# Four layers of a transformer on one core: the norm's pieces re-placed in the loops' tails, filler transposes on TensorE, and a re-ordered gate

## The diff under test

- `begin`: TensorE transposes the identity 36 times before its first work; ScalarE calls a root once at the start; the rows of groups 0 and 1 are normalised on VectorE; the gate's weights are loaded and transposed here.
- Loop tails: sums and squares of the first of the three groups go into the last steps with scores; its transposes stand after the last value products, those of the other two after the last output product, in other banks; the roundings and remainders of these two go to the next block. The normalised rows have three buffers.
- `middle`: those two roundings and remainders stand between the first gates; a product waits for the reader of its own bank half alone.
- `mixture`: rows of group 15 on VectorE, two roundings here, 10 filler transposes before the last transposes and 20 after the last logits. The gate picks its first expert from the shifted logits beside the exponential, and sum, reciprocal and factors go to `weigh`, which runs only if an expert is kept.

```diff
 class Norm:  # xn: 2 buffers -> 3
     def bank(self, G):
-        if G // 4 % 2 and G % 4 < 3:
-            return self.core.S[G % 2][:, 0:512]
-        return self.core.TP[G % 2][:]
+        if G // 4 % 2 == 0 or G % 4 == 3:
+            return self.core.TP[G % 2][:]
+        if G % 4 == 0:
+            return self.core.S[0][:, 0:512]
+        return self.core.ring[(self.last_out[G // 8] + G % 4) % 3][:]
...
 Attention.tensor, after the value products of a step:
-            if n + 4 <= s <= n + 6:
-                self.norm.turn(pe, self.group + s - n - 4)
+            if s == n + 6:
+                self.norm.turn(pe, self.group)
+        r = self.fill["out", n // 4 - 1]
+        for g in (1, 2):
+            self.wait_emptied(pe, r + g - 3)
+            self.norm.turn(pe, self.group + g)
...
     def norm_scalar(self, act, late):
-        if late in (1, 2):
-            norm.square(act, G + late - 1)
+        if -4 <= late < 0:
+            norm.square(act, G, range(late + 4, late + 5))
         if late == 2:
+            norm.square(act, G + 1)
+        if late == 3:
             norm.root(act, G)
-        if late == 3:
             norm.root(act, G + 1)
             norm.square(act, G + 2)
         if late == 4:
             norm.root(act, G + 2)
-        if 4 <= late <= 6:
-            norm.round(act, G + late - 4)
+        if late == 6:
+            norm.round(act, G)
...
     def norm_vector(self, dve, late):
-        if 0 <= late <= 2:
-            wait(dve, self.dve_moved, self.emptied[self.fill["out", self.n // 4 - 4 + late]][1])
-            norm.stats(dve, G + late)
+        if late == 0:
+            norm.variance(dve, G)
+        if late in (-5, 0, 2):
+            g = (-5, 0, 2).index(late)
+            wait(dve, self.dve_moved, self.emptied[self.fill["out", self.n // 4 - 4 + g]][1])
+            norm.stats(dve, G + g)
...
+def busy(core, times):
+    for _ in range(times):
+        core.nc.tensor.transpose(core.O[:, 0:P], core.ident[:], core.ident[:])
...
 begin:
-            norm.apply(pool, 0)
             val.split(pool)
-            norm.apply(pool, 1)
             norm.apply(pool, 2)
...
+            norm.apply(dve, 0)
...
+            nc.scalar.activation(norm.std[0:1, 0:1], core.ones_row[:, 0:1], ACT.Sqrt)
             norm.square(act, 0)
...
             pe.wait_ge(const_ready, 1)
+            busy(core, WARM)          # 36
+            pe.wait_ge(gw_loaded, 16)
+            nc.tensor.transpose(core.PJ[:, 0:E], gw[:], core.ident[0:E, 0:E]).then_inc(gw_turned, 1)
             norm.turn(pe, 0)
...
 middle:
-                    if u >= 2:
-                        pe.wait_ge(silued, u - 1)
-                        pe.wait_ge(hidden, u - 1)
-                    for k, ready in enumerate((gated, upped)):
+                    for k, (ready, read) in enumerate(((gated, silued), (upped, hidden))):
+                        wait(pe, read, u - 1)
...
+                    if u in (1, 2):
+                        norm.round(act, 4 + u)      # DVE: norm.rest(dve, 4 + u)
...
 mixture:
-                pe.wait_ge(loaded, 16)
-                nc.tensor.transpose(core.PJ[:, 0:E], gw[:], core.ident[0:E, 0:E]).then_inc(gw_turned, 1)
-                pe.wait_ge(gw_copied, 1)
                 for g in range(3):
                     logits(g)
+                busy(core, KEEP)          # 10
                 norm.turn(pe, 15)
                 logits(3).then_inc(logits_done, 1)
+                busy(core, 20)
...
+                norm.round(act, 13)
                 norm.square(act, 15)
                 norm.root(act, 15)
+                norm.round(act, 14)
                 norm.round(act, 15)
...
                 nc.vector.tensor_tensor(left[:], logits, by_row(most[:]), ALU.subtract).then_inc(shifted, 1)
+                then(nc.vector.scalar_tensor_tensor(out=score[:], in0=left[:], scalar=0.0, in1=by_expert(order[:]),
+                                                    op0=ALU.is_equal, op1=ALU.mult))
+                then(nc.vector.reduce_max(most[:], score[:], AX.X))
+                then(nc.vector.tensor_tensor(first[:], score[:], by_row(most[:]), ALU.is_equal))
                 dve.wait_ge(exped, 1)
-                then(nc.vector.reduce_sum(total[:], probs[:], AX.X))
-                then(nc.vector.reciprocal(total[:], total[:]))
-                then(nc.vector.tensor_tensor(probs[:], probs[:], by_row(total[:]), ALU.mult))
-                top(probs, first)
...
-                then(nc.vector.tensor_tensor(probs[:], probs[:], first[:], ALU.mult))
                 dve.wait_ge(summed, 1)
...
-                then(nc.vector.tensor_tensor(factor[:], probs[:], by_expert(keep[:]), ALU.mult))
                 then(nc.vector.reduce_max(any_kept[:], keep[0:1, :], AX.X))
```

More of the change, by code:

```diff
@@ L24 @@
 LAG = 3
+WARM = 36
+KEEP = 10
 CAP = int(1.25 * TOK / E)
@@ L80, in sem @@
             return ctx.enter_context(nc.semaphore(f"norm_{n}"))
-        self.xn = [sb(f"xn{k}", [P, LANES, C]) for k in range(2)]
+        self.xn = [sb(f"xn{k}", [P, LANES, C]) for k in range(3)]
         self.square_of = sb("square_of", [P, LANES, C])
@@ L88, in __init__ @@
         self.xl = sb("xl", [P, TOK], F32R)
+        self.last_out = [None, None]
         self.dve_done = sem("dve_done")
@@ L134, in scale, with apply @@
         nc.vector.tensor_tensor(self.rstd[:, s], self.rstd[:, s], self.tmp[:, s], ALU.mult).then_inc(self.scaled, 1)
-    def apply(self, pool, G):
+    def apply(self, eng, G):
         s = self.cols(G)
-        pool.wait_ge(self.scaled, G + 1)
-        wait(pool, self.turned, G - 1)
+        eng.wait_ge(self.scaled, G + 1)
+        wait(eng, self.turned, G - 2)
         for n, t in enumerate(range(s.start, s.stop)):
-            tile = self.core.nc.gpsimd.tensor_scalar(self.xn[G % 2][:, n, :], self.core.x[:, t, :],
-                                                     self.neg_mean[:, t:t + 1], self.rstd[:, t:t + 1],
-                                                     ALU.add, ALU.mult)
+            tile = eng.tensor_scalar(self.xn[G % 3][:, n, :], self.core.x[:, t, :], self.neg_mean[:, t:t + 1],
+                                     self.rstd[:, t:t + 1], ALU.add, ALU.mult)
         tile.then_inc(self.xn_ready, 1)
@@ L150, in rest, with square @@
             .then_inc(self.split, 1)
-    def square(self, act, G):
+    def square(self, act, G, tiles=range(LANES)):
         act.wait_ge(self.mean_ready, G + 1)
-        for n, t in enumerate(range(G % 4 * LANES, (G % 4 + 1) * LANES)):
+        for n in tiles:
+            t = G % 4 * LANES + n
             tile = self.core.nc.scalar.activation(self.square_of[:, n, :], self.core.x[:, t, :], ACT.Square,
                                                   bias=self.neg_mean[:, t:t + 1], accum_out=self.squares[:, t:t + 1])
-        tile.then_inc(self.squared, 1)
+        if n == LANES - 1:
+            tile.then_inc(self.squared, 1)
     def root(self, act, G):
@@ L172, in turn @@
         pe.wait_ge(self.xn_ready, G + 1)
-        if G >= 14:
-            pe.wait_ge(self.rounded, G - 1)
-        else:
+        if G == 15:
+            pe.wait_ge(self.rounded, G)
+        elif G // 4 % 2 == 0:
             wait(pe, self.split, G - 1)
+        elif G == 7:
+            pe.wait_ge(self.split, G)
         for n in range(LANES):
-            last = self.core.nc.tensor.transpose(self.bank(G)[:, n * P:(n + 1) * P], self.xn[G % 2][:, n, :],
+            last = self.core.nc.tensor.transpose(self.bank(G)[:, n * P:(n + 1) * P], self.xn[G % 3][:, n, :],
                                                  self.core.ident[:])
@@ L236, in __init__ @@
         self.count_ring()
+        norm.last_out[group // 8] = self.fill["out", self.n // 4 - 1]
     def loop_memory(self, ctx):
@@ L669, in norm_vector @@
         norm, G = self.norm, self.group
-        if 0 <= late <= 2:
-            wait(dve, self.dve_moved, self.emptied[self.fill["out", self.n // 4 - 4 + late]][1])
-            norm.stats(dve, G + late)
[L673 to L676, removed]
+        if late == 0:
[4 more added lines that the diff above has]
+            norm.stats(dve, G + g)
         if late == 3:
+            norm.scale(dve, G)
+            norm.variance(dve, G + 1)
+            norm.scale(dve, G + 1)
+        if late == 4:
             norm.variance(dve, G + 2)
-        if late == 4:
             norm.scale(dve, G + 2)
-        if 4 <= late <= 6 and G // 4 < 3:
-            norm.rest(dve, G + late - 4)
+        if late == 6 and G // 4 < 3:
+            norm.rest(dve, G)
 class FeedForward:
@@ L800, in begin @@
         x_loaded = [sem(f"x_loaded{g}") for g in range(4)]
-        const_ready, const_step = sem("const_ready"), sem("const_step")
+        const_ready, const_step, gw_loaded = sem("const_ready"), sem("const_step"), sem("gw_loaded")
+        gw_turned, gw_copied = sem("gw_turned"), sem("gw_copied")
+        gw = ctx.enter_context(nc.sbuf_tensor("begin_gw", [E, C], F32))
         block = ctx.enter_context(nc.Block())
@@ L811, in _ @@
```

(109 more changed lines are left out.)

10 lines of the change are left out of this document (3 added, 7 removed).

## What the kernel has to compute

```python
x = L0_attn_inputs                                   # (2, 1024, 128)
x = x + L0_attn(layernorm(x))      # 32 query heads over 16 key heads of 64, ALiBi, causal
x = x + L0_ffn(layernorm(x))       # silu(x wg) * (x wu), then wd; 384 wide
x = x + L1_attn(layernorm(x))      # 16 heads of 64, causal, bias on the output
x = x + L1_ffn(layernorm(x))       # 8 experts, top 2, capacity 320

# L1_ffn: an expert that more than 320 of the 4096 choices name is dropped as a whole
probs = softmax(x @ gate_w.T); top2_w, top2_idx = top_k(probs, 2)
counts = bincount(top2_idx.reshape(-1), length=8); keep = counts <= 320
```

## Baseline

| | |
|---|---|
| time, median of 3 | 1517.89 us (1516.77 to 1518.31) |
| profiled execution | 1518.3 us, span 1516.5 us |
| PE busy | 1440.4 us (95%) |
| DVE busy | 1134.9 us (75%) |
| ACT busy | 1092.1 us (72%) |
| POOL busy | 647.4 us (43%) |

### One profiled run, no edit

How to read it: one execution, slowest core, us unless ns; L and a number is a source line. 1 busy time by engine, 2 the same in 40 slices (tenths; PEclk the granted TensorE clock), 3 DMA queues, 4 the chain that set the end, 5 groups by cost and what they waited for, 6 DMA issues and landing times. The chain is left out here.

```text
span 1516.5 us, 39090 instructions
## 1 busy us (share of the span) xinstructions
PE 1440.4 (95%) x14460; PEld 971.5 (64%) x14460; DVE 1134.9 (75%) x2994; ACT 1092.1 (72%) x2620; POOL 647.4 (43%) x940
## 2 busy tenths in 40 slices
PE   6899999999999999999999999888999999999995
PEld 4666666666666666666666666576666666666664
DVE  4777777777777777777777777567777777777773
ACT  4777777777777777777777777557777777777773
POOL 4344444444444444444444444343444444444441
PEclk9999999999999999999999999999999999999996
DMA  1000000000000000000000000000000000000000
GB/s 52 21 2 7 7 2 7 7 1 7 7 2 7 7 2 7 7 2 7 7 2 7 4 2 2 27 0 5 2 7 7 2 7 7 2 7 3 2 2 28
DMA packets 19580, 11.03 MB, mean 7 GB/s; under 512 B 7864, under 2 KB 19136, under 8 KB 19392
## 3 DMA queue, kind: packets, MB, share of 16 engines
q1 hardware_dynamic: 19392, 8.53, 2.1%
HBM read 7.48 MB, written 1.05 MB: 6 GB/s over the span
## 5 line engine op out<-in xcount | busy, mean ns | idle before, releaser
L381 POOL TENSOR_SCALAR a_prob<-a_prob,a_recip 128x128 f32<-128x128 f32 (+7 forms) x768 | 566.3, 751 | 766.5 <-DVE a_recip L635 766.5
L541 ACT ACTIVATE a_prob<-a_prob,a_neg_max 128x128 f32<-128x128 f32 (+7 forms) x768 | 592.4, 771 | 142.9 <-DVE a_neg_max L615 136.9
L615 DVE CUSTOM_DVE_ANT_0 a_prob<-scores,att_rel 128x128 f32<-128x128 f32 (+7 forms) x768 | 549.9, 753 | 117.8 <-PE scores L451 112.0
L485 PE MATMUL O<-a_PT,att_V 128*64 128x512 f32 (+3 forms) x2304 | 435.5, 499 | 0.0
L468 PEld LDWEIGHTS TP<-ident,a_prob 64*128 64x128 f32 x4616 | 278.1, 138 | 176.8 <-issue 121.2
L468 PE MATMUL TP<-ident,a_prob 64*128 64x64 f32 x4616 | 367.7, 231 | 20.2 <-ACT a_PT L550 17.0
L451 PE MATMUL scores<-a_Kh,a_Qh 64*128 64x512 f32 (+3 forms) x1152 | 287.2, 393 | 3.9 <-DVE a_Ql L603 2.8
L550 ACT ACTIVATE a_PT<-TP 128x512 f32<-128x512 f32 (+3 forms) x385 | 187.7, 487 | 102.5 <-PE TP L468 50.6
L451 PE MATMUL scores<-a_Kl,a_Qh 64*128 64x512 f32 (+3 forms) x1152 | 256.7, 344 | 0.0
L626 DVE COPY a_PT<-TP 128x512 f32<-128x512 f32 (+3 forms) x384 | 212.4, 553 | 55.9 <-PE TP L468 54.3
L451 PE MATMUL scores<-a_Kh,a_Ql 64*128 64x512 f32 (+3 forms) x1152 | 251.3, 343 | 0.0
(11 more groups left out here) (114 smaller groups left out, 1379.8 us busy)
## 6 DMA issues: line engine op xcount, KB each, us to landing
x<-L_attn_inputs SPq DMA_DIRECT2D x4, 256.0 KB, 4.8
att_raw<-L_attn_W_qkv SPq DMA_DIRECT2D x16, 64.0 KB, 2.0
att_raw<-L_attn_W_qkv SPq DMA_DIRECT2D x32, 32.0 KB, 1.9
att_w_o<-L_attn_W_out SPq DMA_DIRECT2D x16, 64.0 KB, 1.8
out<-x SPq DMA_DIRECT2D x1, 1024.0 KB, 5.1
a_wv<-L_attn_W_qkv SPq DMA_DIRECT2D x1, 512.0 KB, 5.9
a_wv<-L_attn_Wv SPq DMA_DIRECT2D x1, 512.0 KB, 3.5
att_raw<-L_attn_Wq SPq DMA_DIRECT2D x8, 64.0 KB, 2.0
```

Source lines behind the costliest of these rows:

```text
L381: nc.gpsimd.tensor_scalar(p, p, self.recip[:, h, e % 4:e % 4 + 1], 0.0, ALU.mult, ALU.add)\
L485: mm = nc.tensor.matmul(core.O[h * D:(h + 1) * D, lo:512], self.V[:, b * QT + k, j * D:(j + 1) * D], self.PT[g][:, h, k, lo:512], start=(k ...
L541: nc.scalar.activation(p[:, 0:nk], p[:, 0:nk], ACT.Exp, bias=self.neg_max[:, h, e % 4:e % 4 + 1], scale=-1.0, accum_out=self.row_sum[:, h, ...
L615: nc.vector.tensor_tensor_reduce(out=self.prob[h][s % 4][:, 0:nk], in0=core.S[h][:, 0:nk], in1=self.rel[:, SEQ - nk:SEQ], scale=-slope / 8 ...
```

## Expected

TensorE was taken to limit both attention loops, hardly touched; gains were sought in four short stretches where it waits or runs at half pace. 6 (tails) + 5 (gate) + 3 (start) - 1 (loop steps) = 13 us: 1504.5 us, between 1498 and 1511.

## Timing with the edit

New time over old: 0.9936, so faster.

The changed kernel takes 1507.91 us (median of 4, 1507.28 to 1508.48) against 1517.62 us for the kernel before (4 runs beside them): a ratio of 0.9936, 95% interval 0.992 to 0.9952. It is 9.7 us faster. The profiled execution took 1507.28 us, its span is 1505.5 us; before, 1518.3 us with a span of 1516.5 us. So the two traces are 11.0 us apart, a little more than the medians.

What follows compares the result with a forecast made beforehand.

Steps and rivals of the forecast that it cites:

- Tails: Two attention loop tails: 3.5 us taken back in each, 0.5 us given to two late transposes; 3 us, twice.
- The first half of the argument: Loop tails: between the last two output products TensorE waits for the normalised rows, 1.52 us idle, more on weight loads.
- The second half: Loop tails: half pace after a wait on ScalarE, 2.07 us against 1.16 us for the same product, counted among the losses.
- Middle: Between the loops: late roundings and remainders cost ScalarE and VectorE about 1.3 us each, finer bank waits return it; nothing.
- Gate: Gate at the end: first operation 3 us earlier, shorter chain of operations from there to the last 2 us.
- holds for part of it: Gate: early logits and rows on VectorE bring the first operation 3 us earlier, if the pace holds for part.
- Start: Kernel start: warmed matmuls, a table load and slower GpSimd pieces off the path give 3 us.
- Warming: Start: products' matmuls take 0.63 us until about 19 us, then 0.39 us; warmed, they contribute to the 3 us.
- The third step: Start: a 1.28 us table load leaves the path, part of the 3 us.
- Moved pieces in full loop steps: Attention loops: squares and sums moved into full loop steps cost 1 us in all.
- The strongest other side: Filler transposes at half pace, moved pieces stalling both loops and the middle: near 1522 us; chance of slower 0.03.

## Afterwards

### Why the prediction was right in the sum and off in its terms

The forecast was 1504.5 us, between 1498 and 1511 us, from a sum of 13 us; the kernel took 1507.91 us, 9.7 us less than before. The direction and the range held. There is no single cause. The trace shows 2.5 and 2.7 us from the two tails, 4.2 us from the gate, 1.6 us from the middle and 1.0 us from the start, and 1.0 us lost in the loops. That these add up near the forecast is in part luck: the middle gave 1.6 us that nobody forecast, and the start gained for another reason than the one given.

**Tails: 6 us forecast, 5.2 us found, partly for another reason.** The first half of the argument was right: TensorE had stopped inside the value products for normalised rows that weren't ready. With the transposes behind the value products, 9.05 us instead of 11.81 us pass from the next to last output product to the last, though GpSimd starts the rows at the same distance from the first of them (4.78 us against 4.77 us). With the sums and squares alone put back to their old steps that distance stayed at 4.78 us and the span at 1505.4 us in one execution, against 1505.5 us, so the place of the transposes is the cause. The second half, that half pace would go with the wait, failed: the output product still took 2.07 us, and in a run whose tail kept the full clock the tail was no shorter, 37.1 us against 37.2 us, because the last transposes then waited 1.28 us for GpSimd. And what left the tails was not all gain: with the old tails the middle took 0.55 us less and the gate's first part 1.37 us less, because the roundings were done by then and the third group's logits, which now wait for theirs, ran ahead of the rest. With the whole tail change put back the kernel took 1510.44 us, 2.5 us more.

**Middle (the feed-forward): nothing forecast, 1.6 us found.** The term was mis-sized on both sides. The roundings and remainders that moved there were priced at 1.3 us and cost 0.55 us; the finer bank waits were to return as much and were worth 1.9 us: with the old, coarser waits put back the middle went from 54.18 us to 56.11 us.

**Gate: 5 us forecast, 4.2 us found.** The shorter chain of VectorE's operations on the logits was priced right (2 us forecast, 2.5 us found; with the old order alone put back it took 7.34 us instead of 5.02 us). The first part, up to the first of these operations, was to gain 3 us and gained 1.65 us. The step that failed is that the pace "holds for part of it": the clock stood at 0.50 from 1490 to 1496 us, and the ten filler transposes held the last real ones back by 2.2 us, while the logits behind them ran 0.8 us faster. Without any fillers the gate's first part took 8.98 us instead of 10.31 us. The 0.8 us is luck: in the traces of five other kernels with these ten fillers the last logits ran at full pace once and took 1.87 us instead of 1.06 us four times. And the fillers stood in the way only because the third group's logits, ahead of them in the queue, waited for a rounding that the change had moved out of the tail: with the old tails the fillers ended as the last rows were ready, and the first part took 8.94 us. So the 1.3 us that the fillers cost and the 1.37 us that the late roundings cost here are largely the same time.

**Start: 3 us forecast, 1.0 us found, no more than runs of the same start differ.** Two steps failed. Warming gave no pace that lasted: TensorE waited twice for 2 us and more after the fillers, and the products ran at half pace until 18.4 us. And VectorE was taken to be fast at the normalised rows; it was slower than GpSimd had been (2.44 us against 1.74 us), because GpSimd split the weights beside it. The third step, the table load off the path, held: the first root ran at 6.80 us instead of 7.70 us. But the first product came 1.0 us later than before the change (14.38 us against 13.39 us), and the 1.0 us by which the loop begins earlier comes from elsewhere, above all from a later wait of 1.29 us for GpSimd's rows that is gone. It is no more than the spread: kernels with the same start began the loop at 40.85 to 42.1 us, the changed one at 41.88 us, the one before at 42.87 us. With the split held back until the rows were written they took 1.11 us, and the first product began at 11.71 us.

**Moved pieces in full loop steps: 1 us forecast, nothing found.** The moved sums and squares run between the last but three sum of a loop and its next to last output product. In the two loops that stretch takes 25.58 and 25.68 us, against 25.60 and 25.94 us before, and 25.61 and 26.04 us with the pieces put back. The loops are 0.7 and 0.3 us longer ahead of it, where none of these pieces stands, and with the old tails the first is as long (886.12 us against 886.23 us, 885.55 us before); the cause of that is open.

**The strongest other side**, fillers at half pace and moved pieces that stall the loops and the middle, for some 1522 us in all, was true in one part: the fillers cost 2.1 us of time as a whole (1505.80 us without them), far too little to turn the result. The 36 at the start didn't hold the rows up: they took 5.64 us, 0.16 us each, and ended 4.5 us before the first rows came to be transposed.

The Trainium skill, "SBUF — State Buffer", section "Who interferes with whom", says that VectorE and GpSimd share a pair of memory ports under an exclusive lock, and that a VectorE instruction with two inputs in the on-chip memory SBUF contends with a GpSimd instruction that reads it. The trace agrees at the start: VectorE's operation on two such inputs, 0.16 us long elsewhere, begun at 8.21 us, ended at 9.32 us, as GpSimd's subtraction did (8.04 to 9.30 us).

### What to carry to other kernels

Where one engine runs through a queue in order, look for instructions in it whose data come late, and put them behind work that doesn't need them. Work done earlier makes the data earlier only if it was what they waited for: here the early sums and squares left the rows where they were, behind a root that still waited its turn on ScalarE. Before work is moved to a faster engine, look at what runs beside it at that moment. Filler work needs its own account: it is in the queue ahead of real work, and it pays only if the pace it buys is still there when the data come.

### What the runs showed of the hardware that was not expected

The clock fell without a long gap. In the changed kernel TensorE waited 0.63 us for GpSimd and 0.62 us for ScalarE within two microseconds (1473.7 to 1475.4 us), and the granted clock read 0.74 and 0.84 in the windows from 1474 and from 1478 us; in the kernel without fillers the same two waits, of the same lengths, went by at 1.00, and so they did in the kernel with all fillers and the old order of the gate's operations. So the same tail runs at either pace. In the old tail that seems to matter: put back, it took 15.7 us in the one profiled execution, where the eight value products fell into the half pace after a 2.71 us wait (3.24 us, against 1.94 us before the change), and that execution took 1513.54 us, the other three 1509.55 to 1510.51 us; that the pace made this difference is not shown, since the three have no trace. Fillers gave no safety: ten of them in the gate ran at half pace for the greater part of 2.37 us, and in four of six traces the logits behind them ran at half pace as well.
